# The last grouped 1x1 convolution in plain float32 on two row halves, in place of three float32r passes

**Trace summary.** One profiled execution on the slowest core, in us unless ns is written; L12 is line 12 of the kernel. 1 busy time (PEld: TensorE's weight loads), 2 busy tenths in 40 slices (PEclk: granted clock), 3 DMA queues, 4 the chain that ended last, 5 costly groups with the idle time before them and its releaser, 6 DMA issues.

```text
span 485.3 us, 7945 instructions; the slowest of 8 cores (468.4 to 485.3 us)
## 1 busy us (share of the span) xinstructions
PE 433.2 (89%) x2793; PEld 345.7 (71%) x2793; DVE 341.6 (70%) x783; ACT 269.4 (56%) x597; POOL 154.4 (32%) x166
## 2 busy tenths in 40 slices
PE   0899999999897877599998997899898999899993
PEld 0678678888633767599777975699667876687762
DVE  2456285454135997798978988599968998699364
ACT  2354355444314555677676755757655785567344
POOL 1000000000034546565653554254543445240000
PEclk9988888888887879999999998989998999999998
DMA  7899749895369989999996999669996999675005
GB/s 188 258 342 322 269 167 271 248 255 173 88 154 287 306 295 287 321 314 313 305 322 196 312 329 301 232 191 318 326 248 170 267 271 308 222 239 198 1 28 190
DMA packets 48772, 119.27 MB, mean 246 GB/s; under 512 B 5243, under 2 KB 19835, under 8 KB 48732
## 3 DMA queue, kind: packets, MB, share of 16 engines
q0 software_dynamic: 22480, 81.54, 53.7%
q1 hardware_dynamic: 26252, 37.23, 24.6%
HBM read 101.44 MB, written 17.31 MB: 245 GB/s over the span
## 4 chain that ended last, share of the span: by engine, by line
PE 51%; DVE 21%; DMA 17%; issue 4%; ACT 4%; SPq 2%; POOL 1%; ACTq 0%; POOLq 0%; DVEq 0%
DMA corners<-corner_table,samples 12%; DVE val L1039 11%; PE psR L637 6%; PE psV L555 5%; PE psD L575 4%; DMA y<-in_x 4%; PE psD L523 4%; PE psD L524 3%; PE psD L525 3%; PE psD L576 3%; PE psD L577 3%; DVE valT_lo L1046 3%; PE psA L523 3%; PE psA L524 3%; PE psA L525 3%
## 5 line engine op out<-in xcount | busy, mean ns | idle before, releaser
L455 POOL DMA_INDIRECT corners<-corner_table,samples x153 | 148.8, 973 | 197.2 <-DVE val L1039 117.5
L1039 DVE SCALAR_TENSOR_TENSOR val<-corners,samples,val 128x256 f32<-128x256 f32 (+1 forms) x360 | 150.6, 478 | 21.6 <-ACT val L785 21.4
L785 ACT ACTIVATE val<-corners,samples 128x256 f32<-128x256 f32 (+1 forms) x252 | 111.0, 499 | 55.7 <-DMA corners<-corner_table,samples 55.4
L575 PE MATMUL psD<-valT_hi,w_hi 128*128 128x384 f32 (+2 forms) x216 | 80.1, 371 | 17.5 <-DVE valT_lo L1046 17.4
L555 PE MATMUL psV<-const_sb,val 128*128 128x128 f32 (+1 forms) x504 | 77.4, 279 | 4.7 <-DVE val L1039 4.7
L798 ACT ACTIVATE valT_hi<-psV 128x384 fp32r<-128x384 f32 (+2 forms) x108 | 49.3, 457 | 54.9 <-PE psV L555 54.7
L902 DVE TENSOR_TENSOR x_lo<-y,x_hi 128x512 fp32r<-128x512 f32 x64 | 41.6, 688 | 51.1 <-ACT x_hi L727 50.8
L555 PEld LDWEIGHTS psV<-const_sb,val 128*128 128x128 f32 (+1 forms) x504 | 63.0, 145 | 12.0 <-issue 6.0
L576 PE MATMUL psD<-valT_hi,w_lo 128*128 128x384 f32 (+2 forms) x216 | 71.3, 330 | 0.0
L577 PE MATMUL psD<-valT_lo,w_hi 128*128 128x384 f32 (+2 forms) x216 | 71.2, 330 | 0.0
L575 PEld LDWEIGHTS psD<-valT_hi,w_hi 128*128 128x128 f32 x216 | 41.9, 194 | 33.1 <-DVE valT_lo L1046 28.6
(11 more groups left out here) (131 smaller groups left out, 567.4 us busy)
## 6 DMA issues: line engine op xcount, KB each, us to landing
y<-in_x SPq DMA_DIRECT2D x14, 1024.0 KB, 17.0
corner_table<-pixels SPq DMA_DIRECT2D x32, 256.0 KB, 4.8
out<-y SPq DMA_DIRECT2D x12, 384.0 KB, 6.7
out<-y SPq DMA_DIRECT2D x12, 320.0 KB, 3.0
raw<-in_w POOLq DMA_DIRECT2D x6, 512.0 KB, 8.4
corners<-corner_table,samples POOLq DMA_INDIRECT x153, 7.2
y<-in_x SPq DMA_DIRECT2D x4, 512.0 KB, 11.0
raw<-in_w SPq DMA_DIRECT2D x2, 512.0 KB, 8.7
```

Of the source, the lines that this page charges most:

```text
L455: nc.gpsimd.indirect_dma_start(corners[0:parts, n % GS, :], None, cells, bass.IndirectOffsetOnAxis(ap=index.bitcast(U32), axis=0),).then_i ...
L575: pe.matmul(psD[o][:, 0:px], w2_hi[:, m, k, chunk], hi, start=k == 0 and m == 0, stop=False)
L785: nc.scalar.activation(val[0:parts, g % 2, sum_of(t, corner), :], corners[0:parts, n % GS, corner * CMID:(corner + 1) * CMID], ACT.Copy, s ...
L1039: v.scalar_tensor_tensor(total, corners[0:parts, slot, corner * CMID:(corner + 1) * CMID], sample(h, corner, t, k)[0:parts], total, ALU.mu ...
```

**Starting point.**

- time, median of 3 runs (lowest to highest): 488.04 us (484.14 to 520.68)
- time of the profiled execution: 487.14 us
- its span on the slowest core (core 4): 485.3 us
- spans of the eight cores: 468.4 to 485.3 us
- granted TensorE clock, cores 4 and 5: 0.920, 0.926
- granted TensorE clock, the other cores: 0.972 to 0.980
- busy on core 4: TensorE, VectorE, ScalarE, GpSimd: 433.2, 341.6, 269.4, 154.4 us
- chain that ended last, by engine: TensorE 51%, VectorE 21%, DMA 17%, ScalarE 4%

**Reference program.**

```python
# layer 0
out = relu(bn1(conv1x1(x, w1)))                  # 1024 -> 256
offset = conv3x3(out, w_off) + b_off             # 18 channels
out = relu(bn2(deform_conv3x3(out, offset, w2))) # bilinear gather of 4 corners, 9 taps
x = relu(bn3(conv1x1(out, w3)) + x)              # 256 -> 1024
# layer 1, four groups, m1 and m2 are 0/1 masks on 8x8 patches
out = relu(gconv1x1(x * m1, w1)) * m2            # 1024 -> 256
out = relu(gconv3x3(out, w2)) * m2
out = gconv1x1(out, w3)                          # 256 -> 1024, 64 channels in each group
x = relu(out + x)
```

**Change tried.** The last grouped 1x1 loads its weights as they are and multiplies them with the masked result of the 3x3 directly, each product as one plain float32 matmul on each half of the array's rows. The rounding of `gb` on ScalarE, the subtraction on VectorE, and the split of the gw3 weights in the first stage go away, with their buffers and semaphores. gw3 comes by a transfer of its own behind gw2. The scratch buffer of the coordinates no longer shares its place with `gb_hi` and `gb_lo`.

```diff
-        gw3_hi = sb("gw3_hi", [P, 2, 256], F32R)
-        gw3_lo = sb("gw3_lo", [P, 2, 256], F32R)
+        gw3_sb = sb("gw3_sb", [P, 2, 256])
...
-            for sb_w, w in ((gw1_sb, gw1), (mask_sb, maskr), (gw2_sb, gw2)):
+            for sb_w, w in ((gw1_sb, gw1), (mask_sb, maskr), (gw2_sb, gw2), (gw3_sb, gw3)):
...
                 if k == 0:
-                    pe.wait_ge(gb_rest, 2 * e + slot + 1)
+                    pe.wait_ge(gb_ready, 2 * e + slot + 1)
...
-                hi, lo = gb_hi[:, slot, :], gb_lo[:, slot, :]
-                for w, gb, start, stop in ((gw3_hi, hi, True, False), (gw3_lo, hi, False, False), (gw3_hi, lo, False, True)):
-                    for half in range(2):
-                        rows = slice(64 * half, 64 * half + 64)
-                        mm = pe.matmul(bank_g3(e, 2 * pair + half)[:, 0:px], w[rows, slot, chunk], gb[rows, 0:px],
-                                       start=start, stop=stop)
-                        if stop:
-                            mm.then_inc(g3_done, 1)
+                for half in range(2):
+                    rows = slice(64 * half, 64 * half + 64)
+                    pe.matmul(bank_g3(e, 2 * pair + half)[:, 0:px], gw3_sb[rows, slot, chunk], gb[rows, slot, 0:px],
+                              start=True, stop=True).then_inc(g3_done, 1)
...
-            def gb_rounded(e, slot):
-                px = OUT_PX[e]
-                act.wait_ge(gb_raw, 2 * e + slot + 1)
-                if e:
-                    act.wait_ge(g3_done, KC * (e - 1) + 4 * (slot + 1))
-                nc.scalar.activation(gb_hi[:, slot, 0:px], gb_relu[:, slot, 0:px], ACT.Copy).then_inc(gb_high, 1)
...
-                [(1, 2), (2, 1), (2, 5), (3, 1), (4, 1), (5, 1), (5, 6), (6, 3)])}
+                [(1, 2), (2, 1), (2, 5), (3, 1), (4, 1), (5, 1), (5, 6)])}
...
             def gb_mask(e, slot):
                 px = OUT_PX[e]
                 if e:
-                    dve.wait_ge(gb_rest, 2 * (e - 1) + slot + 1)
+                    dve.wait_ge(g3_done, KC * (e - 1) + 4 * (slot + 1))
...
-            def gb_low(e, slot):
-                px = OUT_PX[e]
-                dve.wait_ge(gb_high, 2 * e + slot + 1)
-                v.tensor_tensor(gb_lo[:, slot, 0:px], gb_relu[:, slot, 0:px], gb_hi[:, slot, 0:px].bitcast(F32), ALU.subtract
-                                ).then_inc(gb_rest, 1)
```

More of the change, by code:

```diff
@@ L185, in build_program @@
         def_lo = sb("def_lo", [P, MC, PIX], F32R, group=late)
-        gb_relu = sb("gb_relu", [P, 2, PIX], group=late)
+        gb = sb("gb", [P, 2, PIX], group=late)
         with ExitStack() as first:
@@ L199, in build_program @@
         deformed = sb("deformed", [P, MC, PIX], group=late)
[L201 to L204, removed]
+        batch_scratch = sb("batch_scratch", [P, 7 * BATCH_TILES[-1] * NOFF], group=late)
         valT_hi = sb("valT_hi", [P, MC, PIX], F32R, group=late)
@@ L213, in build_program @@
         split = [[flat(a) for a in parts] for flat, *parts in (
-            (flat2, w1, w1_hi[:], w1_lo[:]), (flat3, w2, w2_hi[:], w2_lo[:]), (flat2, w3, w3_hi[:], w3_lo[:]),
-            (flat2, gw3, gw3_hi[:], gw3_lo[:]))]
+            (flat2, w1, w1_hi[:], w1_lo[:]), (flat3, w2, w2_hi[:], w2_lo[:]), (flat2, w3, w3_hi[:], w3_lo[:]))]
         rounds = [[a[:, i:min(i + RAW, a.shape[1])] for a in parts]
@@ L279, in build_program @@
         g2_done = sem("g2_done")
-        gb_raw = sem("gb_raw")
-        gb_high = sem("gb_high")
-        gb_rest = sem("gb_rest")
+        gb_ready = sem("gb_ready")
         g3_done = sem("g3_done")
@@ L606, in gconv1 @@
                 if c == 0 and slot == 0:
-                    pe.wait_ge(weights_in, 16 * 4)
+                    pe.wait_ge(weights_in, 16 * 5)
                     pe.wait_ge(coord, CRD_DONE[-1])
@@ L614, in gconv1 @@
                 elif c == LAST:
-                    pe.wait_ge(gb_raw, 2 * c)
+                    pe.wait_ge(gb_ready, 2 * c)
                 pe.wait_ge(y_ready, KC * c + 4 * (slot + 1))
@@ L654, in gconv3 @@
                     else:
-                        pe.wait_ge(gb_raw, 2 * e + 2)
+                        pe.wait_ge(gb_ready, 2 * e + 2)
                 elif e == LAST - 1:
@@ L861, in _ @@
                     position(calls, 0, deformed_high, (c, 0), (c, 1))
-                if s >= 2:
-                    position(calls, 1, gb_rounded, (c - 1, 0), (c - 1, 1))
                 if 2 <= s < N_B:
@@ L871, in _ @@
                     position(calls, 6, out_relu, *((LAST - 1, m) for m in range(KC)))
-                    position(calls, 7, gb_rounded, (LAST, 0), (LAST, 1))
                     position(calls, 8, out_relu, *((LAST, m) for m in range(KC)))
@@ L1090, in ga_mask @@
                 if c == 0 and slot == 0:
-                    dve.wait_ge(weights_in, 16 * 4)
+                    dve.wait_ge(weights_in, 16 * 5)
                     dve.wait_ge(coord, CRD_DONE[-1])
@@ L1105, in gb_mask @@
                 if e:
-                    dve.wait_ge(gb_rest, 2 * (e - 1) + slot + 1)
+                    dve.wait_ge(g3_done, KC * (e - 1) + 4 * (slot + 1))
                 dve.wait_ge(g2_done, e + 1)
-                v.scalar_tensor_tensor(cells_of(rows_of(gb_relu[:, slot, 0:px])),
+                v.scalar_tensor_tensor(cells_of(rows_of(gb[:, slot, 0:px])),
                                        cells_of(rows_of(psR[slot][:, 0:px])), 0.0,
-                                       mask_of(OUT_START[e], 2 + slot, OUT_ROWS[e]), ALU.max, ALU.mult).then_inc(gb_raw, 1)
-            def gb_low(e, slot):
-                px = OUT_PX[e]
-                dve.wait_ge(gb_high, 2 * e + slot + 1)
-                v.tensor_tensor(gb_lo[:, slot, 0:px], gb_relu[:, slot, 0:px], gb_hi[:, slot, 0:px].bitcast(F32), ALU.subtract
-                                ).then_inc(gb_rest, 1)
+                                       mask_of(OUT_START[e], 2 + slot, OUT_ROWS[e]), ALU.max, ALU.mult).then_inc(gb_ready, 1)
             def out_add(e, m):
@@ L1151, in _ @@
                     position(calls, 1, y_add, (c, 0), (c, 1))
-                if s >= 2:
-                    position(calls, 1, gb_low, (c - 1, 0), (c - 1, 1))
                 if 2 <= s < N_B:
@@ L1167, in _ @@
                     position(calls, 8, gb_mask, (LAST, 0), (LAST, 1))
-                    position(calls, 8, gb_low, (LAST, 0), (LAST, 1))
                     position(calls, 8, out_add, *((LAST, m) for m in range(KC)))
```

**After the run.** Change in run time: -2.9%.

The changed kernel is faster: its time over that of the kernel before is 0.9707, with a 95% interval of 0.9651 to 0.9763. At some 485 us before that is 14 us less, about 471 us. In some executions of either kernel one die (cores 0 to 3, or 4 to 7) takes some per cent longer at a lower clock; the ratios and ranges here leave these out, and the plain medians of all six executions (486.0 us after, 486.56 us before), which hold them, say nothing.

The account below looks back on a forecast made before the run. At the start of the last five block steps VectorE's wait for ScalarE's rounding of gb bounds; right behind, TensorE and VectorE are full. Terms: 8 + 2.5 + 1 - 3 = 8.5 us less, 488.0 to 479.5 us, range 473 to 486 us.

Parts of the forecast that it names:

- The term of the wait: Start of the last five block steps: VectorE no longer waits for ScalarE's rounding of gb, 8 of 9.9 us gained.
- the discount of 2 us: Block steps: only 8 of 9.9 us counted, since VectorE soon meets interpolated corners and rounded valT, also from ScalarE.
- The work of the split: Subtraction off VectorE's chain, 1.0 us a step, half of five counted, 2.5 us; rounding and subtraction at the end, 1.0 us.
- The products: Last grouped 1x1 on TensorE: plain float32 costs 0.5 us more in each of six blocks, 3 us.
- the risk: Products on TensorE: plain row halves do not overlap, two chunks take 1.18 us, 13 us more over six blocks, near 490 us.

Follow-up runs that it names:

- VectorE's wait alone: Changed kernel with rounding and subtraction put back, VectorE's subtraction waiting for ScalarE's rounding, TensorE waiting for gb alone: 0.9993 of the kernel before.
- the three passes: Changed kernel with three float32r matmuls per product on rounded gb and weights, no split in block steps, low parts left out: 0.9775 of the kernel before.

**Why the prediction was right in its mechanism and too small in its size.**

The forecast was 479.5 us, 8.5 us less than 488.0 us, with a range down to 473 us. The kernel gained 14 us and took about 471 us. The direction and the mechanism were right, the time was outside the range. Some 5.5 us of the difference are gain that was not foreseen. The other 3 us are the base: 488.0 us was the median of three executions, while those that the ratio counts average 485.2 us. A gain of 14 us from 488.0 us would have been 474 us, just inside the range.

**The main cause** of the measured gain is a wait of VectorE. Its program held the subtraction for the low part of `gb` right before the next interpolation, and ScalarE came to the rounding that it needs only behind its share of the interpolation and its roundings of `valT`. With the split put back in full the kernel took 1.0045 of its old time, all of the gain gone; with the same two instructions and neither waited for it took about 0.979; with VectorE's wait alone 0.9993. At 485 us the waits are worth about 12 us, and VectorE's alone 10. The 0.979 has two executions behind it, and the intervals of the other two ratios are some 5 us wide, so that 12 and 10 us are not told apart for certain. The Trainium skill, "TensorE: Matmul & The Clock Gate", section "Architectural detail: the array is 16× 32×32, not 1× 128×128", says that VectorE's queue is strictly first in, first out. By that rule, nothing behind a waiting instruction gets past it, and the trace agrees: five interpolations stood behind a subtraction that waited 2.71 us.

**The term of the wait was the step that failed.** The prediction booked 8 us of the 9.9 us that VectorE was seen waiting in four places, on the ground that VectorE would soon meet other waits for ScalarE. The waits cost 12 us. Two things were wrong in the term. The first is the discount of 2 us: VectorE's wait alone cost 10 us, about all that it stands still in that kernel (9.2 us on the median core). Its wait for the rounding of `valT` did rise from before to after (10.7 to 15.1 us on the median core, from 170 us on), but the two kernels that have the split, one with its waits and one without, show 13.9 and 13.8 us, so the waits taken out did not come back there. The second is TensorE: before the change it stood still 8.0 us for the same subtraction, and nothing was booked for that. Holding TensorE alone, until the rounding, cost about 4 us (0.9869 against 0.979). The two overlap: with VectorE's wait alone TensorE waited 14.7 us for `valT` in place of 7.9 us. VectorE's standing still also delays the corner buffers that it frees. With the waits GpSimd waited 121.2 us for them, without 109.0 us, and in the stretch of one core with the mask in it the DMA share was 0.65 before and 0.93 after. How the 12 us divide between late gathers and the rest was not tried by itself.

**The work of the split** was booked at 2.5 us, half of what five steps take on VectorE, and 1 us for the two instructions at the end, 3.5 us together. Work without those waits measured about 4 us (0.979 of two executions against 0.9707), with ScalarE's own wait for the mask in it. The end by itself, from the last mask on, went from 9.1 to 8.2 us. This term held, as far as the few executions can tell.

**The products** were booked at 3 us more, on the ground that two row halves of TensorE's array overlap in plain float32 as four quarters do. The overlap is there: two chunks of 320 pixels took 0.74 us, not the 1.18 us that the prediction named as the risk, had they not overlapped. The Trainium skill, "TensorE: Matmul & The Clock Gate", Part 3, says that matmuls in different row groups run at the same time; the 0.74 us agree. The chain shows 0.10 us more for 320 pixels, and 0.84 us against 0.71 to 0.80 us for 384, an estimate of some 2 us over 24 pairs. In the time it is not clear of noise: with the whole split and its waits in place plain products gave 1.0045 of the kernel with three passes (interval 0.9988 to 1.0102), and without a split the three passes gave 0.9775 against 0.9707. So the 3 us are neither borne out nor refuted; the kernel with the split put back suggests 2, the three passes none.

**The sum.** By ratios, at 485 us: 12 us for the waits, 4 for the work, 2 back for the products and the split of gw3, 14 in all. The three add up because they are steps from one ratio to the next. Booked were 8, 3.5 and 3. Of the 5.5 us between the two sums 4 are in the waits: VectorE's was taken for less than its idle time, and nothing was kept for TensorE, which waited for the same subtraction.

**What to carry to other kernels.**

When an engine keeps its program order and one of its instructions waits for another engine, price the wait by everything placed behind it, other engines' buffers included: here 9.9 us of waiting seen on VectorE, and 8.0 us on TensorE for the same subtraction, cost 12 us together. A half of a number split that goes to and fro between two engines costs more by its place than by its work (12 against 4 us), so before dropping it, or keeping it, look at what each engine has between the two ends. A matmul form that is slightly slower by itself (0.74 against 0.64 us) can be the faster choice when it needs no prepared operands.

**What the runs showed of the hardware.**

- Plain float32 matmuls of 64 rows by 128 columns on the two row halves overlap: a pair of chunks took 0.74 us at 320 pixels, where four quarter-array matmuls of the grouped 3x3 took 0.59 us (2.36 us for four rounds). The pair is not as cheap as the quarters, though the pixels are the same. Each plain float32 matmul stands in the trace as two entries: 96 for the 48 of the last grouped 1x1.
- In the first trace of before, cores 4 and 5 were granted 0.81 of the clock from about 20 us on through the first stage (0.82 or 0.83 from 20 to 40 us, 0.81 in each 20 us from 40 to 140 us), with TensorE busy 17.87 to 20 us in each 20, and gathered from 139.9 and 137.3 us where the other cores began at 125.0 to 129.5. The Trainium skill, "TensorE: Matmul & The Clock Gate", Part 1, tells of a peak-current limiter at 13/16, 1.95 GHz, once three cores of a die run dense matmuls; the figure agrees, but here only two cores of the die showed it. Cores 6 and 7 were granted 1.00 from 20 to 120 us with TensorE busy 18.38 to 19.87 us in each 20. The time of that execution, 487.14 us, was no different from nine others of the same kernel (483.3 to 488.2 us), in which no core had a mean clock below 0.960.
